# Spreading the inverse deviation of a layer norm in fp32 instead of three bf16 parts

**Profile.** One profiled execution on the slowest core, in us unless ns is written; L12 is line 12 of the kernel. 1 busy time (PEld: TensorE's weight loads), 2 busy tenths in 40 slices (PEclk: granted clock), 3 DMA queues, 4 the chain that ended last, 5 costly groups with the idle time before them and its releaser, 6 DMA issues. The chain is left out here.

```text
span 5828.0 us, 196609 instructions
## 1 busy us (share of the span) xinstructions
PE 4543.9 (78%) x92266; PEld 2072.3 (36%) x92266; DVE 2992.7 (51%) x2906; ACT 3195.1 (55%) x2497; POOL 576.2 (10%) x164
## 2 busy tenths in 40 slices
PE   6778777878878887787888888788878887856766
PEld 2334333222344443222444442222444432214555
DVE  6677774123766662215666662116766642125555
ACT  4446445766555556666555556675555556653222
POOL 1111110000111110001111110001111100000000
PEclk8678788887788888887888888887888888876555
DMA  2333332000233331000323321002333221002010
GB/s 45 123 117 89 103 116 82 22 7 14 75 110 86 86 109 57 11 5 21 110 82 91 107 80 50 9 4 58 87 94 105 79 67 41 2 12 85 22 32 15
DMA packets 372348, 366.14 MB, mean 63 GB/s; under 512 B 248942, under 2 KB 307694, under 8 KB 370158
## 3 DMA queue, kind: packets, MB, share of 16 engines
q1 hardware_dynamic: 371566, 353.94, 21.2%
HBM read 246.89 MB, written 106.95 MB: 61 GB/s over the span
## 5 line engine op out<-in xcount | busy, mean ns | idle before, releaser
L792 POOL TENSOR_TENSOR xsq<-h 128x2048 f32<-128x2048 f32 x160 | 576.0, 3600 | 4535.8 <-ACT h L804 4535.8
L804 ACT ACTIVATE h<-ps,cb 128x2048 f32<-128x2048 f32 x320 | 631.0, 1972 | 706.0 <-PE ps L457 630.5
L679 DVE TENSOR_TENSOR h<-ps,h 128x1024 f32<-128x1024 f32 x640 | 738.6, 1216 | 293.4 <-PE ps L474 293.3
L711 DVE STREAM_TRANSPOSE hturn<-h 128x2048 f32<-128x2048 f32 x256 | 590.2, 2306 | 369.5 <-issue 260.4
L816 ACT ACTIVATE h<-h,bet,gam 128x2048 f32<-128x2048 f32 x320 | 670.6, 2096 | 164.8 <-DVE h L679 164.8
L515 PE MATMUL ps<-hturn,dft_y 32*32 32x256 f32 x16384 | 623.0, 604 | 123.1 <-DVE hturn L711 112.0
L457 PEld LDWEIGHTS ps<-idft_y,zturn 28*64 28x64 f32 x32768 | 543.6, 193 | 389.8 <-issue 389.1
L457 PE MATMUL ps<-idft_y,zturn 28*64 28x64 f32 x32768 | 593.6, 294 | 75.8 <-issue 75.2
L847 ACT ACTIVATE xsq<-ps,b 128x1024 f32<-128x1024 f32 x512 | 542.2, 1110 | 95.9 <-PE ps L576 87.4
L587 PE MATMUL ps<-xsq,f 128*64 128x512 f32 x2048 | 543.6, 655 | 60.1 <-ACT hturn L855 56.0
L782 DVE TENSOR_SCALAR tok<-ps,b 128x512 f32<-128x512 f32 x32 | 24.0, 750 | 1033.7 <-PE ps L598 1033.7
(11 more groups left out here) (151 smaller groups left out, 4137.7 us busy)
## 6 DMA issues: line engine op xcount, KB each, us to landing
mix_w<-scr_w SPq DMA_DIRECT2D x336, 384.0 KB, 4.7
scr_x<-xs SPq DMA_DIRECT2D x128, 288.0 KB, 3.8
xm<-scr_x SPq DMA_DIRECT2D x512, 72.0 KB, 2.2
scr_y<-ym SPq DMA_DIRECT2D x96, 384.0 KB, 6.3
yx<-scr_y SPq DMA_DIRECT2D x512, 72.0 KB
mix_w<-in_l_mix SPq DMA_DIRECT2D x48, 384.0 KB, 5.1
scr_w<-mix_w SPq DMA_DIRECT2D x48, 384.0 KB, 2.6
scr_p<-pos_s SPq DMA_DIRECT2D x8, 1024.0 KB, 3.9
```

The costliest lines, as they stand in the source:

```text
L679: v.tensor_tensor(hv, ps[:, 4 + 2 * (j % 2):6 + 2 * (j % 2), :], hv, ALU.mult).then_inc(z_done, 1)
L711: v.transpose(ht[:].rearrange("p a b c -> p (a b c)"), h[b][:, g, 2 * ip:2 * ip + 2].rearrange("p a w n -> p (a w n)")).then_inc(ht_done, 1)
L792: nc.gpsimd.tensor_tensor(sq, hv, hv, ALU.mult).then_inc(sq_half, 1)
L804: s.activation(h[b][:, g, :, w, :], ps[:, 0:4, :], ACT.Identity, bias=cb[:, k:k + 1]).then_inc(y_cp, 1)
```

**Old kernel.**

- Time, median of 3: 5844.03 us (5843.26 to 5847.95)
- Profiled execution: its own time, and its span: 5829.82 us, 5828.0 us
- TensorE matmul (PE): busy 4543.9 us, 78%
- TensorE weight load (PEld): busy 2072.3 us, 36%
- VectorE (DVE): busy 2992.7 us, 51%
- ScalarE (ACT): busy 3195.1 us, 55%
- Mean granted TensorE clock: 0.797
- Spread, L474: 1280 matmuls

**Computes.**

```python
def layer_norm(x, g, b):
    mu = jnp.mean(x, axis=-1, keepdims=True)
    var = jnp.mean((x - mu) ** 2, axis=-1, keepdims=True)
    return (x - mu) * jax.lax.rsqrt(var + EPS) * g + b

h = layer_norm(x @ fc0_w + fc0_b, ln0_g, ln0_b)
for i in range(4):
    x1 = spectral_conv(h, w1[i], w2[i])          # rfft2, 12x12 modes kept, mixed over channels, irfft2
    x2 = einsum('bchw,oc->bohw', h, conv_w[i]) + conv_b[i]
    h = layer_norm(x1 + x2, ln_g[i], ln_b[i])    # then gelu, but for the last
h = gelu(h @ fc1_w + fc1_b); h = gelu(h @ fc2_w + fc2_b); h = h @ fc3_w + fc3_b
```

**Change tried.** The spread products read the whole fp32 value with an fp32 0/1 matrix that takes the first of the four copies only (weight 1 in place of three ones). The two operations that formed the parts are left out, and with them the constant `minus` and the conversion of the matrix to bf16.

```diff
-            sel[:, half, 0:3, quad, half, quad, :] = 1
+            sel[:, half, 0, quad, half, quad, :] = 1
...
-    high = rstd[:].bitcast(BF16).rearrange("p (n e) -> p n e", e=2)[:, :, 1]
...
-    selb = sb("selb", [P, 2, P], BF16)
+    ones_w, sel = sb("ones_w", [P, 2, 32]), sb("sel", [P, 2, P])
...
-    NST = 5
-    NSETUP = 23
+    NST = 3
+    NSETUP = 22
...
-                m = mm(ps[:, 4 + 2 * (j % 2) + r, :], selb[32 * ct:32 * ct + 32, w, :], high[32 * ct:32 * ct + 32, :],
+                m = mm(ps[:, 4 + 2 * (j % 2) + r, :], sel[32 * ct:32 * ct + 32, w, :], rstd[32 * ct:32 * ct + 32, :],
                        start=True, stop=True)
...
-        v.tensor_copy(selb[:].rearrange("p a b -> p (a b)"), sel_f).then_inc(setup_v, 1)
...
             v.scalar_tensor_tensor(out=rstd[:], in0=newt[:], scalar=1.5, in1=rstd[:], op0=ALU.add, op1=ALU.mult
                                    ).then_inc(st_done, 1)
-            need(dve, st_done, NST * u + 3)
-            v.scalar_tensor_tensor(out=newt[:], in0=high, scalar=minus[:, 0:1], in1=rstd[:], op0=ALU.mult, op1=ALU.add
-                                   ).then_inc(st_done, 1)
-            need(dve, st_done, NST * u + 4)
-            v.scalar_tensor_tensor(out=rstd[:], in0=newt_high, scalar=minus[:, 1:2], in1=newt[:], op0=ALU.mult,
-                                   op1=ALU.add).then_inc(st_done, 1)
```

More of the change, by code:

```diff
@@ L105, in constants @@
         for quad in range(IG):
-            sel[:, half, 0:3, quad, half, quad, :] = 1
-    part = row % 16 // 4
-    minus = np.stack([-((part == 1) | (part == 2)).astype(f8), -(part == 2).astype(f8)], 1)
+            sel[:, half, 0, quad, half, quad, :] = 1
     sign = np.where(row >= 64, -1.0, 1.0)
@@ L117, in constants @@
                k_dft_y=dft_y, k_dft_x=dft_x, k_idft_x=idft_x, k_idft_y=idft_y, k_own0=own0,
-               k_centre=centre, k_ones_w=ones_w.reshape(P, 64), k_sel=sel.reshape(P, 2 * P), k_minus=minus,
+               k_centre=centre, k_ones_w=ones_w.reshape(P, 64), k_sel=sel.reshape(P, 2 * P),
                k_sign=sign[:, None], k_flip=flip.reshape(P, 24), k_mask3=mask3.reshape(P, 4 * 32))
@@ L223, in tokenizer @@
     rstd, newt = sb("rstd", [P, CH]), sb("newt", [P, CH])
-    newt_high = newt[:].bitcast(BF16).rearrange("p (n e) -> p n e", e=2)[:, :, 1]
-    high = rstd[:].bitcast(BF16).rearrange("p (n e) -> p n e", e=2)[:, :, 1]
     tok = sb("tok", [P, CH])
@@ L234, in tokenizer @@
     conv, f0 = sb("conv", [P, LAYERS, C]), sb("f0", [P, 2, C])
-    ones_w, minus = sb("ones_w", [P, 2, 32]), sb("minus", [P, 2])
-    selb = sb("selb", [P, 2, P], BF16)
+    ones_w, sel = sb("ones_w", [P, 2, 32]), sb("sel", [P, 2, P])
     sign, flip = sb("sign", [P, 1]), sb("flip", [P, 24])
@@ L243, in tokenizer @@
     raw = h[1][:, G - 1].rearrange("p a b n -> p (a b n)")
-    sel_f, mask3, centre = raw[:, 0:256], raw[:, 256:384], raw[:, 384:512]
+    mask3, centre = raw[:, 256:384], raw[:, 384:512]
     f0_raw, conv_raw, cb_raw = raw[:, 512:544], raw[:, 544:672], raw[:, 672:677]
@@ L356, in _ @@
         consts = [(dft_y, "k_dft_y"), (dft_x, "k_dft_x"), (idft_x, "k_idft_x"), (idft_y, "k_idft_y"),
-                  (ones_w, "k_ones_w"), (minus, "k_minus"), (sign, "k_sign"), (flip, "k_flip"), (f1, "l_fc1"),
+                  (ones_w, "k_ones_w"), (sel, "k_sel"), (sign, "k_sign"), (flip, "k_flip"), (f1, "l_fc1"),
                   (f2, "L0_tok_fc2_w"), (gam, "l_gam"), (bet, "l_bet"), (b1, "l_b1"), (b2, "l_b2"), (b3, "l_b3")]
-        views = [(sel_f, "k_sel"), (mask3, "k_mask3"), (centre, "k_centre"), (f0_raw, "l_fc0"), (conv_raw, "l_conv"),
+        views = [(mask3, "k_mask3"), (centre, "k_centre"), (f0_raw, "l_fc0"), (conv_raw, "l_conv"),
                  (cb_raw, "l_cb"), (f3_raw, "l_fc3"), (own0, "k_own0")]
@@ L375, in _ @@
             load_piece(n)
-        need(sp, setup_v, 9)
+        need(sp, setup_v, 8)
         load_images(7)
@@ L421, in _ @@
         mm(ps[:, 7, 0:NORMS], centre, cb_raw, start=True, stop=True).then_inc(setup_mm, 1)
-        need(pe, setup_v, 9)
+        need(pe, setup_v, 8)
         def pointwise(u, w):
@@ L657, in _ @@
         v.reduce_sum(conv_sum, conv_raw.rearrange("p (l c) -> p l c", l=LAYERS), AX_X).then_inc(setup_v, 1)
-        need(dve, setup_v, 6)
+        need(dve, setup_v, 5)
         v.scalar_tensor_tensor(out=f0_raw, in0=f0_sum.broadcast_to([P, C]), scalar=-1.0 / C, in1=f0_raw,
@@ L671, in _ @@
         v.tensor_copy(cb[:], ps[:, 7, 0:NORMS]).then_inc(setup_v, 1)
-        need(dve, setup_v, 9)
+        need(dve, setup_v, 8)
         def scale(u, j):
@@ L797, in _ @@
         need(act, setup_in, NSETUP * 16)
-        s.activation(epst[:], minus[:, 0:1], ACT.Copy, bias=EPS, scale=0.0).then_inc(eps_set, 1)
-        need(act, setup_v, 9)
+        s.activation(epst[:], b3[:], ACT.Copy, bias=EPS, scale=0.0).then_inc(eps_set, 1)
+        need(act, setup_v, 8)
         def copy_out(u, w):
```

**Effect.** Change in run time: +4.5%.

| | before | after |
|---|---|---|
| Time, median of 4 runs each | 5845.99 us (5843.26 to 5852.3) | 6109.32 us (6103.35 to 6120.97) |
| Ratio, 95% interval | | 1.0451 (1.0432 to 1.047) |
| Profiled span | 5828.0 us | 6110.8 us |
| Mean granted clock | 0.797 | 0.808 |

A forecast was written before the change was run, and what follows sets the result against it. TensorE and VectorE were taken to bound the cycle in turn, with VectorE setting it after the change. 155 units of 0.78 us (121 us), less 36 us and some 10 us, plus 75 us: 5919 us, range 5855 to 5990.

The forecast's parts named there:

- filled with fp32 passes they should keep the clock up, which gives back about 0.8 us: At the spreads before the channel product: fp32 passes replace waiting and keep TensorE's clock up, giving back about 0.8 us.
- near 6000 us: Case in which the clock stays low: the fp32 spreads cost twice as much and the kernel comes near 6000 us.
- What was put on top: Added cost over all units: 155 of 0.78 us are 121 us, less some 10 us for TensorE waits that absorb a little.
- The first scaling was to start 0.65 us later: At each unit's first spread: the longer fp32 product delays VectorE's first scaling by 0.65 us.
- the later products nearly hide behind scalings of 1.15 us: At the spreads after the first: one scaling of 1.15 us covers one spread; hand-overs add some 0.1 us.
- VectorE was to set the unit then: At the forward transform's start: VectorE, ending its turn of h, is 0.75 to 0.8 us late and sets the cycle.
- TensorE 0.4 us late: After the channel product: TensorE is delayed about 1.2 us by the spreads, less about 0.8 us from the clock.
- The credit for the removed operations: At the spreads that waited for the second removed VectorE operation, 41 times, 35.9 us in all: 36 us credited.
- No slack behind the spreads: Later in the cycle that VectorE sets: no slack found to take up its lateness of 0.75 to 0.8 us.

**Why the prediction was wrong.**

The main cause of the measured loss (263 us, 4.5%) is that TensorE's clock falls to its lower level while the fp32 spread products run. With these products merely widened from 32 to 64 rows by zero weights, so that a spread fills four of the array's row groups instead of two, the kernel took 5931.84 instead of 6109.32 us: some 171 to 177 us hang on the clock (the lower figure by the ratios to the kernel before). In the changed kernel itself, the stretch from the first spread to the channel product took a mean of 6.00 us in the 61 ordinary units in which spreads ran at the lower level, and 4.69 us in the 15 in which none did. (Ordinary units are the 76 with an inverse and a forward transform and no mixing.) With the products widened 14 units were slowed instead of 61.

The rest is 91.5 us, 5931.84 against 5840.35 us of the kernel before on the same chip. It is a net figure: the cost of fp32 products with the clock mostly held, less the 15 us that leaving out the two VectorE operations alone is worth.

The prediction said slower, 5919 us, range 5855 to 5990. The direction was right and the size was not.

- **The step that failed:** "filled with fp32 passes they should keep the clock up, which gives back about 0.8 us". I took the clock's fall before the change for the result of TensorE's waiting between short bf16 products, and concluded that busy passes would prevent it. In the changed kernel the clock fell all the same. In one unit, TensorE was busy 2.58 of the 3.05 us from the first spread to the fall, and 3.00 of 3.00 us in the stretch around and behind it, where the granted clock was 0.57 (1.00 is 2.4 GHz, 0.50 is 1.2 GHz). The last two of the four spreads took 3.24 us, where, widened and with the clock at 1.00, they took 2.26 us. The channel product behind them, which I expected at 1.15 us, kept a mean of 1.87 us (1.92 before). In a unit of the kernel with the four row groups filled, TensorE was again busy 2.58 of the first 3.05 us, but the clock stayed at 1.00. The channel product took a mean of 1.14 us in that kernel. The prediction did name a low clock as a danger ("near 6000 us"), but only as the case beyond the range, and too cheap by 109 us.
- **The cost at full clock was about right.** The forecast of 5919 us, 75 us above the kernel before, was the sum with the clock held; with the products widened and the clock mostly held the kernel took 5931.84 us, 91.5 us above. What was put on top was 111 us by the forecast and 106.5 us measured (91.5 and the 15 us of the operations); the rest of the difference is the credit named below. The first scaling was to start 0.65 us later; at full clock it starts 0.73 us later (0.44 to 1.17 us after the first spread). That the later products nearly hide behind scalings of 1.15 us was right too: with the first spread alone put back to bf16 in the kernel with 64-row products, and the two operations with it, the time fell by 80.6 us, to 5851.21 us. VectorE was to set the unit then. In the kernel with 64-row products the forward transform does wait for VectorE's turn of h, in 68 of the 76 ordinary units; in one unit it waited 0.43 us.
- **In the changed kernel TensorE sets the unit instead.** The prediction had VectorE set it, with TensorE 0.4 us late: 1.2 us added and 0.8 us of it given back. The stretch up to the channel product grew by 2.38 us in ordinary units, and nothing was given back. In 69 of the 76 the forward transform starts as soon as TensorE is through with the inverse transform.
- **The credit for the removed operations was too large:** 36 us forecast from the waits for the second of them, 15 us measured with only these operations left out. Of the freed 31.8 us of waiting, 12.9 us came back as time in which TensorE waited for no engine that the profile names (18.1 to 31.0 us), and 4.6 us as longer waits for the scalings.
- **No slack behind the spreads:** right; the rest of an ordinary unit took 10.94 us before and 10.86 us after.

The Trainium skill, "TensorE: Matmul & The Clock Gate", section "What's actually happening", says that a hardware monitor sets the clock by how busy TensorE has lately been. The profile's busy time is not that measure here: 2.58 of 3.05 us came before a fall with 32 rows and before none with 64. The same page, Part 3 ("Packing small matmuls"), notes that a product with few rows leaves most of the array idle. That would fit the run in which zero-weight rows mostly held the clock at 1.00. Whether rows or row groups count, why the clock held in 15 units without them, and how a fall is triggered, these runs do not tell.

**What to carry to other kernels.**

Before lengthening matmuls in a stretch where TensorE's clock is low or about to fall, price them at the lower clock unless a run shows otherwise: a busy TensorE is not the same as a clock held up. Where products use few rows, widening them with zero weights costs no time (1.99 us either way here) and may hold the clock; it is a cheap thing to try. When a producer and a consumer alternate over buffers as here, most of the price is that of the first product (80.6 of 91.5 us), and the later ones nearly hide as long as each is shorter than one consumer step.

**What the runs showed of the hardware.**

- With fp32 products of 32 rows (two row groups in use) the granted clock was at 0.50 during part of the spreads in 61 of 76 ordinary units; with the same products over 64 rows and four row groups, in 14. In one unit of each kernel TensorE was busy 2.58 of 3.05 us from the first spread on; the clock fell then in the first and stayed at 1.00 in the second. Mean clock of the whole kernel: 0.808 and 0.880.
- An fp32 product of 128x512 outputs took the same time with 64 rows as with 32. At a granted clock of 1.00 two spreads took 1.99 us in fp32, 0.62 us in bf16.
- The same widening with short bf16 products, between which TensorE waits for VectorE, moved the mean clock only from 0.797 to 0.819 and the time by 18 us.
